# Two graph layers on one core: a different order of loads in the first stage, and of a few instructions where the layers meet

### What does this kernel compute?

```python
# x: (4096, 256) f32, adj: (4096, 4096) int32 of 0 and 1
h = relu(layernorm(x))
mask = (adj > 0)
agg = mask @ h / max(mask.sum(1), 1)
x = x + relu(concat(h @ W_self + b_self, agg @ W_nb + b_nb) @ W_comb + b_comb)

h = relu(layernorm(x))
mask = adj + eye > 0
Wh = (h @ W).reshape(n, 4, 64)                 # four heads
e = leaky_relu(sl[:, :, None] + sr.T[None])    # sl, sr: Wh times a_l, a_r, summed over 64
alpha = softmax(where(mask, e, -inf))          # over the 4096 neighbours
x = x + elu(einsum('nhm,mhd->nhd', alpha, Wh).reshape(n, 256))
```

### What does the change do?

Three edits. In the x stage SyncE's queue puts two parts of adj behind each block of x where it put 4/3 on average: 24 parts in the 12 steps of `k`, not 16, and the loop behind them begins with tile 7 and not 5. On ScalarE the copy of `s_row` goes behind the highs of the first values and the last two signs of `q` 1. On VectorE the signs of `q` 2 go ahead of the first products, and so do `y_c` and `bound`.

```diff
@@ block.sync
             for k in range(XR, NK):                    # XR = 4, NK = 16
                 sp.wait_ge(h_ready, k - XR + 1)
                 x_rows(sp, k, (0, 2), x_in)
-                adj_rows(sp, (k - 1) // 3, ((0, 2), (1,), (3,))[(k - 1) % 3])
-            for n in range(NK // 3, 2 * NT):           # NT = 32
+                adj_rows(sp, k // 2 - 1, (1, 3) if k % 2 else (0, 2))
+            for n in range(NK // 2 - 1, 2 * NT):
                 adj_rows(sp, n, (0, 2, 1, 3))
@@ block.scalar
             nc.scalar.activation(fac[:, 1, :, :], dr, ACT.Exp, scale=SLOPE).then_inc(fac_ready, 1)
+            value_highs(0)
+            signs(0, 1, 1, True)
             act.wait_ge(sT_ready, 1)
             nc.scalar.activation(s_row..., ps_s..., ACT.Copy).then_inc(s_row_ready, 1)
-            value_highs(0)
-            signs(0, 1, 1, True)
             value_highs(1)
             signs(0, 2)
@@ block.vector
             nc.vector.tensor_tensor(dr, ..., r_all, ALU.subtract).then_inc(dr_ready, 1)
-            products(0)
+            signs(0, 2)
             dve.wait_ge(s_compact, 1)
             nc.vector.tensor_tensor(y_c, s_c, r_all, ALU.add).then_inc(expo_step, 1)
             dve.wait_ge(expo_step, 1)
             nc.vector.scalar_tensor_tensor(bound, y_c, SLOPE, y_c, ALU.mult, ALU.max).then_inc(expo_step, 1)
+            products(0)
             lows(0)
-            signs(0, 2)
             products(1)
```

### What did one profiled run look like?

The page is one execution under the profiler, slowest core; times in us unless marked ns, Lnnn a source line. Parts: engine busy times, 40 slices in busy tenths (PEclk is TensorE's granted clock), DMA queues, the critical chain, the costliest instruction groups (busy, mean ns, idle before and its releaser), DMA issues.

```text
span 838.2 us, 26127 instructions
## 1 busy us (share of the span) xinstructions
PE 789.9 (94%) x10791; PEld 724.3 (86%) x10791; DVE 695.5 (83%) x1339; ACT 563.5 (67%) x841; POOL 144.0 (17%) x215
## 2 busy tenths in 40 slices
PE   6888999998999999699999999999999999999995
PEld 4335888877888888489999999999999999999995
DVE  4998877766677774788889999879998889998884
ACT  4663222222222222889999989999989999999991
POOL 2631645533435542000000000000000000000000
PEclk9999999999999999699999999999999999999998
DMA  9989999999999993400411101410110311022001
GB/s 240 277 248 281 288 295 290 276 282 285 321 350 348 333 294 106 111 2 26 82 29 40 50 7 43 100 50 0 50 50 18 83 50 45 5 50 51 13 13 38
DMA packets 95748, 115.68 MB, mean 138 GB/s; under 512 B 61580, under 2 KB 71504, under 8 KB 95696
## 3 DMA queue, kind: packets, MB, share of 16 engines
q1 hardware_dynamic: 78416, 92.50, 40.2%
q0 software_dynamic: 7712, 14.17, 5.7%
q10 hardware_dynamic: 9568, 8.39, 3.5%
HBM read 98.17 MB, written 16.85 MB: 137 GB/s over the span
## 4 chain that ended last, share of the span: by engine, by line
PE 52%; DVE 18%; SPq 9%; ACT 8%; DMA 7%; issue 5%; POOL 1%; DVEq 0%; ACTq 0%
PE ps_x L649 9%; PE ps_a L649 9%; PE ps_t L649 9%; SPq L334 9%; PE ps_t L587 7%; PE ps_t L589 7%; ACT stage L778 6%; PE ps_w L649 4%; PE ps_h L649 4%; DVE stage L1098 4%; DMA stage<-in_adj 3%; DMA mask<-in_adj 2%; DVE stage L1088 2%; DVE stage L1109 2%; DMA own_scratch<-mask 1%
## 5 line engine op out<-in xcount | busy, mean ns | idle before, releaser
L587 PE MATMUL ps_t<-g,mask 128*128 128x257 f16 x1024 | 227.9, 273 | 3.1 <-DVE mask L996 3.1
L589 PE MATMUL ps_t<-g,mask 128*128 128x256 f16 x1024 | 227.9, 272 | 0.0
L778 ACT ACTIVATE stage<-rows,sr 128x1024 int8<-128x1024 f32 x192 | 204.2, 1171 | 5.7 <-PE ps_w L649 5.7
L778 ACT ACTIVATE stage<-bits,sr 128x1024 int8<-128x1024 f32 x192 | 204.3, 1167 | 2.7 <-PE ps_w L649 2.7
L1098 DVE SCALAR_TENSOR_TENSOR stage<-stage,mask 128x1024 int32<-128x1024 int32 x128 | 156.7, 1224 | 21.5 <-ACT stage L778 21.0
L649 PE MATMUL ps_x<-g,stage 128*128 128x130 f16 x2048 | 159.1, 220 | 10.6 <-DVE stage L1109 4.7
L649 PE MATMUL ps_t<-g,stage 128*128 128x130 f16 x2048 | 158.8, 220 | 0.0
L649 PE MATMUL ps_a<-g,stage 128*128 128x130 f16 x2048 | 158.6, 220 | 0.0
L649 PEld LDWEIGHTS ps_x<-g,stage 128*128 128x128 fp8e4 x2048 | 127.5, 98 | 12.8 <-issue 12.6
L649 PEld LDWEIGHTS ps_t<-g,stage 128*128 128x128 fp8e4 x2048 | 127.5, 97 | 0.2
L649 PEld LDWEIGHTS ps_a<-g,stage 128*128 128x128 fp8e4 x2048 | 127.3, 97 | 0.1
(11 more groups left out here) (135 smaller groups left out, 801.8 us busy)
## 6 DMA issues: line engine op xcount, KB each, us to landing
mask<-in_adj SPq DMA_DIRECT2D x152, 256.0 KB, 20.0
stage<-in_adj SPq DMA_DIRECT2D x104, 256.0 KB, 16.1
own_scratch<-mask POOLq DMA_DIRECT2D x16, 256.0 KB, 4.6
rows<-own_scratch POOLq DMA_DIRECT2D x32, 128.0 KB, 6.9
rows<-in_x POOLq DMA_DIRECT2D x128, 32.0 KB, 6.7
bits<-s_scratch SPq DMA_DIRECT2D x8, 512.0 KB, 4.1
rows<-s_scratch SPq DMA_DIRECT2D x8, 512.0 KB, 4.7
late<-x_scratch SPq DMA_DIRECT2D x16, 256.0 KB, 3.1
```

The source lines that it names most:

```text
L587: nc.tensor.matmul(ps_t32[e][:, 0:D + 1], at, g[:, 2 * kk + b, D:2 * D + 1], start=kk + b == 0, stop=kk == NK - 1 and b == 1, skip_group_c ...
L589: last = nc.tensor.matmul(ps_t32[e][:, 0:D], at, g[:, 2 * kk + b, 0:D], start=False, stop=kk == NK - 1 and b == 1, skip_group_check=True)
L778: nc.scalar.activation(sign_bytes(sgn, k, b), srow[gr % 2].rearrange("p (r n) -> p r n", n=2 * P), ACT.Sign, bias=sr[:, 2 * k + b, H + gr ...
```

### How long did it take before?

| what | value |
|---|---|
| median of 3 runs | 840.03 us (835.0 to 857.93) |
| the profiled execution: time, span | 840.03 us, 838.2 us |
| mean granted TensorE clock | 0.988 |
| busy over the span: TensorE, VectorE, ScalarE, GpSimd | 94%, 83%, 67%, 17% |
| chain that ended last: TensorE, VectorE, SyncE's queue, ScalarE, DMA, issue | 52%, 18%, 9%, 8%, 7%, 5% |
| DMA traffic | 115.68 MB, mean 138 GB/s |
| x stage, sum stage, attention stage, about | 0 to 76 us, 76 to 342 us, 350 to 838 us |

### Did it help?

Change in run time: +0.58%.

The changed kernel took 840.14 us (median of 7 runs, 837.47 to 841.25); the kernel before, run beside it, had a median of 835.0 us over all 7 of its runs. The ratio is 1.0058 with a 95% interval of 1.0033 to 1.0084: slower by some 5 us, within 2%. (The comparisons leave out runs that the chip disturbed, such as one of 857.93 us before.)

A forecast was written before the change was run, and what follows sets the result against it. The prediction took TensorE as the pace of the sum stage, with its waits for late adj tiles bounding the gain. It summed 840.0 - 2 (load order) + 1.3 (handoff) = 839.3 us, range 835 to 843.5.

The forecast's parts named there:

- The step that failed first: X stage and sum stage: two more adj tiles loaded early take 2 us off, net of fuller queues for stores and x loads.
- The room in the DMA engines: X stage, 35 to 50 us: share 0.85 against 1.05 later, 3 us of transfer time, plus a guessed 1 to 2 elsewhere.
- The second step: Sum stage: what can come back is bounded by TensorE's waits for late adj tiles, 4.4 us in the stretch from 180 us.
- The base: Time of the kernel before from which the forecast counted: 840.0 us.
- The third step: Handoff to attention: the later copy of s_row starts TensorE's loop 1.8 us later, of which about 1.3 us stays to the end.

### Why was the prediction wrong?

**The main cause.** The kernel became slower by 5 us (835.0 to 840.1 us, ratio 1.0058) because the new load order kept the DMA engines full in the x stage, the first 76 us, which works through x in blocks of 256 rows (from 20 to 35 us a share of 1.04 and 287 GB/s, against 0.94 and 270). GpSimd's queue stores the own rows of each block to HBM, the part of the first layer that comes from a row itself. One such store that had landed in 3.46 us took 7.80; only two buffers exist for these rows, so VectorE stood for 4.44 us and TensorE for 4.85, and TensorE's next six matmuls ran at the lower clock and took 2.74 us in place of 1.47. The first sum started at 82.4 us and not at 76.0. With the load order alone changed the kernel took 839.8 us; with four buffers and the same load order, 833.2, and there VectorE waited for no store.

**The step that failed first: what the earlier tiles bring.** The forecast was a kernel faster by 0.7 us. For the load order it took 2 us off, as a net of more transfer in the x stage and "a part" lost since stores and loads of x share fuller queues. The mechanism of the loss was named, but it was treated as a discount on the gain, and the wait for a free buffer had no term. It was a cost of its own, 6.4 us in the profiled execution, on the path to the first sum. It could have been read from the trace before: VectorE already waited for these stores at three blocks, 0.6 us of it at the very block where it later stood, so two buffers had no slack left there. A store that landed 4.3 us later then stopped VectorE for 3.8 us more. The room in the DMA engines was read from their emptiest stretch, a share of 0.85 from 35 to 50 us; in the 15 us on either side it was 0.94. The page "DMA: Bandwidth & Descriptors" of the Trainium skill says, under "Issuing engines are not separate DMA queues", that transfers issued from different engines run on the same 16 DMA engines and interleave. By that rule more adj on SyncE's queue can slow a store that GpSimd issues, and the trace agrees: the median landing rose from 4.2 to 6.5 us.

**The second step: what was there to gain.** The forecast bounded the gain by TensorE's waits in the sum stage of one profile, 4.4 us from 180 us. That profile was of an execution of 840.03 us, 5 us above the median. In another execution with the same load order (the one with the handoff edits alone, 832.96 us) there was no such wait, and the sum stage took 259.8 us, against 268.3. So the waits for late tiles come in some executions and not in others. How much the usual one had to give back is not settled. The new load order alone raised the median by 3.7 us (836.1 to 839.8) where its trace shows 5.9 us more up to the first sum, so some 2 us may have come back; with four buffers the old and the new load order took 833.3 and 833.2 us, which shows no gain from the earlier tiles. The base had the same flaw: 840.0 was the median of the three runs at hand, one of them of 857.93 us, and over more runs it is 835 to 836.

**The third step: the handoff**, where the attention stage is prepared. It was expected that the copy of s_row, now behind two signs, would start the attention loop 1.8 us later and leave 1.3 us to the end. The mechanism was right. Counted from the last maximum of the handoff, the loop started 2.2 us later, but of this only 0.60 us was left at the start of the second of the 16 groups (40.16 us against 39.56). What took up the rest: a wait of 0.48 us for values went, one of 0.78 for `pos` shrank to 0.19, and the lower clock lasted less far into the loop (the first `q`, one eighth of a group, took 5.5 us and not 5.85). The handoff edits alone gave 834.8 us, ratio 0.9991 with an interval of 0.9967 to 1.0016.

**What remains.** The forecast of 839.3 us lies near the measured 840.1 by luck: its base was 5 us too high, and that stood in for the x stage's cost, which was missing. In the changed kernel's profiled execution TensorE also ran at a granted clock of 0.50 and 0.65 in the first 4 us of the sums; with the handoff edits alone it was 1.00 there, and the sum stage was 1.5 us shorter. Why the clock fell there is open. Not tried was to issue the store that held the stage up ahead of the ten DMAs of row loads that stood before it on GpSimd's queue: its rows were complete at 30.4 us, and it was issued at 33.52. Whether late tiles explain why single runs of the kernel before differ by several microseconds was not tried.

### What carries over to other kernels?

Ahead of filling "free" DMA time, look for the transfer whose landing frees a small ring of buffers, and compare its landing time with the time until the buffer's next use. If there is already a short wait there, a microsecond added to the landing can be a microsecond added to the stage: here 4.3 us more to land became 3.8 us more of waiting. Deepen that ring first. And before a profile's waits are counted as gain, compare that execution's own time with the median: here it was 840.03 us against 835.0, and an execution of 832.96 us with the same load order had no such waits.

### What did the runs show of the hardware that was not expected?

A busier DMA system moved more without hurting the compute engines: with four buffers the engines moved 350 GB/s from 35 to 50 us with the new load order (share 1.02) and 274 with the old (0.91), and the x stage kept its pace (57.7 and 57.5 us from the first own rows to the first sum). What changed was the landing of a 256 KB store, 6.5 us and not 4.5 in the median. A wait of TensorE of 4.85 us cost about 1.3 us more than itself, since six matmuls of 128x512 then took 2.74 us and not 1.47. One and the same idle time can go either way: behind the 2.93 us before the first sum the granted clock stayed at 1.00 in three of the six profiled executions, and was about half for 3 to 6 us in the other three (the changed kernel, and both with four buffers).
